# Two heads' score products in the two halves of the array, and the queries' transfers on ScalarE's queue

**Trace summary.** One profiled execution on the slowest core, in us unless ns is written; L12 is line 12 of the kernel. 1 busy time (PEld: TensorE's weight loads), 2 busy tenths in 40 slices (PEclk: granted clock), 3 DMA queues, 4 the chain that ended last, 5 costly groups with the idle time before them and its releaser, 6 DMA issues. The chain is left out here.

```text
span 573.7 us, 10395 instructions; the slowest of 8 cores (563.4 to 573.7 us)
## 1 busy us (share of the span) xinstructions
PE 467.8 (82%) x3521; PEld 400.5 (70%) x3521; DVE 358.1 (62%) x1176; ACT 247.1 (43%) x483; POOL 203.9 (36%) x208
## 2 busy tenths in 40 slices
PE   4199987798896599988899927789999796899990
PEld 3199975666665389965699925668877585579990
DVE  3768966677763656867246537858786347644643
ACT  2158723465563147723334312445545441433330
POOL 4864937001003505626336646111000012043660
PEclk9998989899998588985999977999999998699996
DMA  7312211543400000009211430524310000111114
GB/s 211 107 54 74 59 32 43 142 113 89 95 2 1 0 2 1 1 17 269 64 29 37 121 106 1 150 78 108 109 38 1 1 2 0 37 29 29 45 40 119
DMA packets 40489, 35.26 MB, mean 61 GB/s; under 512 B 5775, under 2 KB 36771, under 8 KB 40438
## 3 DMA queue, kind: packets, MB, share of 16 engines
q1 hardware_dynamic: 36278, 29.36, 18.9%
q0 software_dynamic: 2048, 4.20, 2.5%
q10 hardware_dynamic: 2112, 1.05, 0.6%
HBM read 23.58 MB, written 10.49 MB: 59 GB/s over the span
## 5 line engine op out<-in xcount | busy, mean ns | idle before, releaser
L917 DVE CUSTOM_DVE_ANT_0 ec_sums<-ec_ps_s,k_within 128x256 f32<-128x256 f32 x128 | 48.1, 421 | 18.4 <-PE ec_ps_s L1106 17.4
L1302 ACT ACTIVATE ec_pT<-ec_ps_t 128x512 f32<-128x512 f32 x64 | 38.2, 598 | 40.5 <-PE ec_ps_t L1128 39.0
L911 DVE TENSOR_REDUCE b_mx<-b_ps_s 128x2 f32<-128x512 f32 x64 | 42.3, 686 | 19.2 <-PE b_ps_s L1106 19.2
L1302 ACT ACTIVATE b_pT<-b_ps_t 128x512 f32<-128x512 f32 x64 | 37.0, 597 | 28.9 <-PE b_ps_t L1119 28.3
L1119 PE MATMUL b_ps_t<-b_qm,b_kz 128*128 128x256 f32 x128 | 36.9, 326 | 5.2 <-DVE b_qm L925 2.2
L1119 PE MATMUL ec_ps_t<-ec_qm,ec_kz 128*128 128x256 f32 x128 | 37.0, 320 | 3.6 <-DMA ec_qs<-q_stack 2.5
L1119 PEld LDWEIGHTS b_ps_t<-b_qm,b_kz 128*128 128x128 f32 x128 | 24.1, 196 | 14.4 <-ACT b_pT L1302 6.3
L1106 PE MATMUL b_ps_s<-b_kz,b_qs 128*128 128x256 f32 x128 | 33.1, 297 | 0.3 <-ACT b_qs L1336 0.3
L1106 PE MATMUL ec_ps_s<-ec_kz,ec_qs 128*128 128x256 f32 x128 | 32.0, 285 | 1.1 <-issue 0.8
L1645 POOL TENSOR_SCALAR c_spread<-k_time,c_tg_sum 65x256 fp32r<-65x256 f32 x16 | 19.8, 1246 | 34.1 <-DVE c_tg_sum L1784 21.4
L1119 PEld LDWEIGHTS ec_ps_t<-ec_qm,ec_kz 128*128 128x128 f32 x128 | 23.4, 189 | 11.8 <-ACT ec_pT L1302 5.0
(11 more groups left out here) (605 smaller groups left out, 1418.8 us busy)
## 6 DMA issues: line engine op xcount, KB each, us to landing
k_rawstack<-in_L_ffn_w SPq DMA_DIRECT2D x12, 256.0 KB, 3.3
k_routed<-in_L_ffn_routed_up SPq DMA_DIRECT2D x8, 256.0 KB, 6.7
k_routed<-in_L_ffn_routed_down SPq DMA_DIRECT2D x8, 256.0 KB, 7.6
b_kz<-k_stack SPq DMA_DIRECT2D x24, 64.0 KB, 2.3
b_qs<-q_stack SPq DMA_DIRECT2D x6, 256.0 KB, 3.6
ec_kz<-k_stack SPq DMA_DIRECT2D x24, 64.0 KB, 2.0
ec_qs<-q_stack SPq DMA_DIRECT2D x6, 256.0 KB, 2.8
k_va<-in_c_sel SPq DMA_DIRECT2D x2, 512.0 KB
```

What stands on the lines that cost most here:

```text
L911: ins = dve.tensor_reduce(mx[:, u, :], ps_s[:, head % 3, :, :], AX.X, ALU.max)
L917: ins = dve.tensor_tensor_reduce(sums[:, head % 2, c, :], ps_s[:, head % 3, c, :], dist["within"][:, c, :], 1.0, LOWEST, ALU.add, ALU.max, ...
L1302: act.activation(pT[:, head % (QUADS * HG), :, :], ps_t[:, head % 2, :, :], ACT.Exp, scale=SM_SCALE).then_inc(sem["probs"], 1)
```

**Old kernel.**

| what | value |
|---|---|
| time of the profiled execution | 575.61 us |
| its span, slowest core | 573.7 us |
| PE busy | 467.8 us (82%) |
| DVE busy | 358.1 us (62%) |
| ACT busy | 247.1 us (43%) |
| POOL busy | 203.9 us (36%) |
| granted TensorE clock, from 360 to 440 us and from 130 to 180 us | 1.00 |
| one output copy on ACT (L1308, first attention, mean) | 379 ns |

**Task.**

```python
# first layer
q, k, v = split(x @ W_qkv.T)               # 16 heads of 8
scores = einsum('bhik,bhjk->bhij', q, k) / sqrt(8)
out = einsum('bhij,bhjk->bhik', softmax(scores), v)
...
# second layer
S = einsum('bthd,buhd->btuh', q, k) - dist_scale * abs(pos_t - pos_u)
S = where(mask_uh, -inf, S) / sqrt(8)
A = einsum('btuh,buhd->bthd', softmax(S, axis=2), v)
```

**Change tried.** The keys' tile now holds two heads side by side, one in the upper and one in the lower 64 rows; the products of scores and turned scores contract over 64 rows. Two heads are issued together in every second slot, with the products of the halves in alternation, and the waits for buffers are those of the pair. The order of heads within a group of four becomes 0, 2, 1, 3. The rows of a stack are ordered so that one transfer writes two terms. ScalarE's queue takes the queries' transfers, ScalarE copies the values, their bias is added by a product of TensorE, and GpSimd normalises the second batch before it zeroes the third keys' tile.

```diff
...
-        kz = [n_.sb(f"kz{b}", [P, GH, HG, SEQ], F32R) for b in range(3)]
+        kz = [n_.sb(f"kz{b}", [P, GH, 2, SEQ], F32R) for b in range(3)]
...
+        def place_of(head):
+
+            n, i = divmod(head, UNIT)
+            g, i = divmod(i, HG)
+            return n, g, (0, 2, 1, 3)[i]
...
+        def half_rows(h):
+            return slice(h // 2 * P // 2, (h // 2 + 1) * P // 2)
...
+                sp.dma_start(terms_of(stacks["k"])[:, 0:2, :], ch[:, 1, :].bitcast(F32).unsqueeze(1).to_broadcast([P, 2, SEQ])).then_inc(sem["stack_k"], 16)
+                sp.wait_ge(sem["c_lo"], 2 * m + 1)
+                sp.dma_start(terms_of(stacks["k"])[:, 2, :], cl[:, 1, :].bitcast(F32)).then_inc(sem["stack_k"], 16)
...
+            pool.wait_ge(sem["rstd"], 2)
+            normalise(1)
             zero_keys(2)
-            pool.wait_ge(sem["rstd"], 2)
...
-                if head >= 3:
-                    pe.wait_ge(sem["max"], head - 2)
+                if head + 1 >= 3:
+                    pe.wait_ge(sem["max"], head + 1 - 2)
 
             def scores(head, c):
-                n, i = divmod(head, UNIT)
-                g, h = divmod(i, HG)
-                ins = pe.matmul(ps_s[:, head % 3, c, :], qs[n % 2][:, g, c * P:(c + 1) * P], kz[n % 3][:, g, h, :], start=True, stop=True)
+                n, g, h = place_of(head)
+                rows = half_rows(h)
+                ins = pe.matmul(ps_s[:, head % 3, c, :], qs[n % 2][rows, g, c * P:(c + 1) * P], kz[n % 3][rows, g, h % 2, :], start=True, stop=True)
...
                 if head >= 2:
-                    pe.wait_ge(sem["probs"], head - 1)
+                    pe.wait_ge(sem["probs"], head)
 
             def scores_turned(head, c):
-                n, i = divmod(head, UNIT)
-                g, h = divmod(i, HG)
-                ins = pe.matmul(ps_t[:, head % 2, c, :], kz[n % 3][:, g, h, c * P:(c + 1) * P], qm[n % 2][:, g, :],
+                n, g, h = place_of(head)
+                rows = half_rows(h)
+                ins = pe.matmul(ps_t[:, head % 2, c, :], kz[n % 3][rows, g, h % 2, c * P:(c + 1) * P], qm[n % 2][rows, g, :],
                                 start=c == 0 or dist is None, stop=dist is None)
...
                 for c in range(CH):
-                    ins = pe.matmul(ps_o[:, 1, c * D:(c + 1) * D], xT[:, c * P:(c + 1) * P], W["v"][:, :], start=True, stop=True)
+                    dst = ps_o[:, 1, c * D:(c + 1) * D]
+                    if W["bv"] is not None:
+                        pe.matmul(dst, W["one"][0:1, 0:1].to_broadcast([1, P]), W["bv"][0:1, :], start=True, stop=False)
+                    ins = pe.matmul(dst, xT[:, c * P:(c + 1) * P], W["v"][:, :], start=W["bv"] is None, stop=True)
...
-                if 0 <= turned < NHEADS:
+                if s % 2 == 0 and 0 <= turned < NHEADS:
                     turned_wait(turned)
-                if 0 <= s < NHEADS:
+                if s % 2 == 0 and 0 <= s < NHEADS:
                     scores_wait(s)
-                for c in range(CH):
-                    if 0 <= turned < NHEADS:
-                        scores_turned(turned, c)
-                    if 0 <= s < NHEADS:
-                        scores(s, c)
-                if 0 <= turned < NHEADS and dist is not None:
-                    distances_turned(turned)
+                if s % 2 == 0 and 0 <= turned < NHEADS:
+                    for c in range(CH):
+                        for head in (turned, turned + 1):
+                            scores_turned(head, c)
+                if s % 2 == 0 and 0 <= s < NHEADS:
+                    for c in range(CH):
+                        for head in (s, s + 1):
+                            scores(head, c)
+                if s % 2 == 0 and 0 <= turned < NHEADS and dist is not None:
+                    for head in (turned, turned + 1):
+                        distances_turned(head)
...
+            def load_queries(n):
+                act.wait_ge(sem["stack_q"], 16 * 2 * (n // 2))
+                act.wait_ge(sem["qm"], n - 1)
+                act.dma_start(qs[n % 2][:, :, :].bitcast(F32), all_rows_of_unit(stacks["q"], n)).then_inc(sem["q_landed"], 16)
+
+            def fill_values(m):
+                act.wait_ge(sem["proj_v"], m + 1)
+                if m >= 2:
+                    act.wait_ge(sem["pv"], (m - 1) * G)
+                v_in = ps_o[:, 1, 0:CH * D].rearrange("p (c h d) -> p c h d", c=CH, d=HD)
+                act.activation(va[m % 2][:, :, :, 0:HD], v_in, ACT.Copy).then_inc(sem["va"], 1)
...
+                    stack_queries(m)
+                if (m := batch_at(s, Q_REST_AT)) and m > 0:
+                    stack_rest_of_queries(m)
+                for i in range(2):
+                    if (m := batch_at(s, Q_LOAD_AT[i])) and m > 0:
+                        load_queries(2 * m + i)
+                if (m := batch_at(s, V_AT)) is not None:
+                    fill_values(m)
...
```

More of the change, by code:

```diff
@@ L40 @@
 HW = P // HG
-ROW_M, ROW_MASK, ROW_DIST = 3 * HD, 3 * HD + 2, 3 * HD + 3
+TERMS = 3
+ROW_M, ROW_M_REST, ROW_MASK, *ROW_DIST = (4 * i + TERMS for i in range(7))
 EPS = 1e-5
@@ L57, in shape_constants @@
     cols[:, 0] = r == ROW_MASK
-    cols[:, 1] = (r == ROW_M) | (r == ROW_M + 1)
+    cols[:, 1] = (r == ROW_M) | (r == ROW_M_REST)
     sel = np.zeros((P, 2, 2, HEADS, HW), np.float32)
-    for which, rest_term in ((0, 2), (1, 1)):
+    for which, rest_term in ((0, 1), (1, 2)):
         for term in range(3):
@@ L66, in shape_constants @@
                 for h in range(HEADS):
-                    sel[h * HD + d, which, int(term == rest_term), h, term * HD + d] = 1
+                    sel[h * HD + d, which, int(term == rest_term), h, (TERMS + 1) * d + term] = 1
     sel = sel.reshape(P, 4 * HEADS * HW)
@@ L80, in shape_constants @@
     rows[AUG_U] = sign * t
-    aug[AUG_T, 0, :, ROW_DIST:ROW_DIST + 2] = 1
-    aug[AUG_U, 1, :, ROW_DIST + 2:ROW_DIST + 4] = 1
+    aug[AUG_T, 0, :, ROW_DIST[0:2]] = 1
+    aug[AUG_U, 1, :, ROW_DIST[2:4]] = 1
     for h in range(HEADS):
@@ L742, in attention @@
     SPREAD = len(K_AT)
-    TERMS = ((0, 0, 1), (0, 1, 0))
+    Q_REST_AT, Q_LOAD_AT = -8, (-5, 3)
     PV_AT, OT_AT = 15, 16
@@ L782, in half, with index_of @@
         return slice(n % 2 * GH, (n % 2 + 1) * GH)
+    def place_of(head):
+        n, i = divmod(head, UNIT)
+        g, i = divmod(i, HG)
+        return n, g, (0, 2, 1, 3)[i]
+    def index_of(head):
+        n, g, h = place_of(head)
+        return n % 2 * UNIT + g * HG + h
+    def half_rows(h):
+        return slice(h // 2 * P // 2, (h // 2 + 1) * P // 2)
     with ExitStack() as ctx:
@@ L832, in rows_of_unit, with terms_of @@
             return stack[n % 2 * UNIT:(n % 2 + 1) * UNIT, :, :].rearrange("(g h) r t -> h r g t", h=HG)
+        def terms_of(stack):
+            return stack.rearrange("h (d s) t -> (h d) s t", s=TERMS + 1)
         def all_rows_of_unit(stack, n):
@@ L845, in begin_stack, with stack_keys @@
                 sp.dma_start(all_rows_of_unit(stacks["k"], n), ks[n][:, :, :].bitcast(F32)).then_inc(sem["stack_k_begun"], 16)
[L846 to L851, removed]
+            def stack_keys(m):
                 if m == 1:
-                    sp.wait_ge(sem["stack_k_begun" if j else "stack_q_begun"], 16 * SPREAD)
+                    sp.wait_ge(sem["stack_k_begun"], 16 * SPREAD)
                 else:
[L855 to L863, removed]
+                    sp.wait_ge(sem["kz"], 16 * HG * (2 * m - 1))
+                sp.wait_ge(sem["c_hi"], 2 * m + 1)
+                sp.dma_start(terms_of(stacks["k"])[:, 0:2, :], ch[:, 1, :].bitcast(F32).unsqueeze(1).to_broadcast([P, 2, SEQ])).then_inc(sem["stack_k"], 16)
+                sp.wait_ge(sem["c_lo"], 2 * m + 1)
+                sp.dma_start(terms_of(stacks["k"])[:, 2, :], cl[:, 1, :].bitcast(F32)).then_inc(sem["stack_k"], 16)
             def place_keys(n):
@@ L867, in place_keys @@
                 if n >= SPREAD:
-                    sp.wait_ge(sem["stack_k"], 16 * 3 * (n // 2))
+                    sp.wait_ge(sem["stack_k"], 16 * 2 * (n // 2))
                 if n >= 3:
@@ L873, in place_keys @@
                     src = rows_of_unit(stacks["k"], n)[h] if n >= SPREAD else ks[n][rows, :, :].bitcast(F32)
[L874 to L879, removed]
+                    sp.dma_start(kz[n % 3][rows, :, h % 2, :].bitcast(F32), src).then_inc(sem["kz"], 16)
             begin_stack(0)
@@ L885, in _ @@
             for m in range(1, BATCH):
-                for j in (1, 0):
-                    stack_projection(m, j)
+                stack_keys(m)
                 for n in (2 * m, 2 * m + 1):
                     place_keys(n)
-                    load_queries(n)
         @block.vector
@@ L902, in split_maxima @@
                 dve.wait_ge(sem["neg"], n + 1)
-                dve.scalar_tensor_tensor(ms[:, :, heads, ROW_M + 1], m_in, -1.0, hi, ALU.mult, ALU.subtract).then_inc(sem["lo"], 1)
```

(59 more changed lines are left out.)

**Estimate beforehand.** The prediction took TensorE's in-order stream to set the pace where the change acts. From 577 us it took 8 (first attention), 2.5 (second) and 1 (entries), summing to 565.5; it predicted 566 us, range 556 to 580.

**Effect.** New time over old: 1.0142, so slower.

The changed kernel takes 585.1 us (median of 4 runs, 582.42 to 586.94) beside 576.53 us of the kernel before (median of 4 runs); the ratio is 1.0142, 95% interval 1.0091 to 1.0192. It is 1.4% slower, where 1.9% faster was forecast. In some executions of any of these kernels the cores of one die get a lower clock and the time is some per cent longer: the ratios leave these executions out, and the times in us are medians of all of them.

The account below looks back on a forecast made before the run.

Parts of the forecast that it names:

- the halves work at once: Both attentions, a pair's score and turned-score products: two heads in the array's halves could cut issue from 0.46 to 0.23 us a head.
- stray work: First attention's loop: small extra work beyond products, exponentials and output copy, raising 0.93 us a head to 1.01.
- the loop: Both attentions: a pair waits for both earlier exponentials, 1.66 us a pair in the first and 2.12 in the second.
- The spans that the prediction started from: Score starts, taken as 72.7 us in the first attention and 80.8 us in the second, for 64 heads each.
- the second attention's loop: Scores and one head's distance products precede the exponential: 2.12 us a pair, 1.22 a head taken, saving 2.5 us.
- the two entries: Entries of both attentions: ScalarE-queued queries, earlier second-batch normalising and fewer stack writes take about 1 us off.
- The named danger: Both attentions: halves run one after the other and ScalarE waits for transfers, giving 583 us; slower by over 1%: 0.17.

**Why the prediction was wrong.**

**Main cause.** The change was forecast to take 11.5 us off (566 us, range 556 to 580) and added 8.2 (577 x 0.0142). The main cause is that a pair of heads holds both buffers of the turned scores, so TensorE starts the next pair only when both exponentials have ended. Products and exponentials, which overlapped between two heads before, now run in turn. With the old issue by heads and whole-array products, but all other parts of the change, the kernel took 0.9922 of the time before; with pairs added it took 1.0441. That is 30 us for the pairing, of which some 6 may be clock. Letting the pair's products work in the two halves of the array then brought it to 1.0142 and returned 17 us. So the 8.2 us are 29.9 for pairs, less 17.2 for halves and 4.5 for the rest. The pairing also makes the scores wait for two of three buffers at once; on core 0 of the changed kernel that wait ended last for 1.7 us in the first attention and never in the second, the wait for an exponential for 6.7 and 8.5 us. No run separates the two.

**Right: the halves work at once.** The prediction put a pair's turned and score products at 0.46 us of issue instead of 0.92, and said that it was not shown. The trace shows 0.66 us instead of the 1.06 of the same pairs over 128 rows, and the products of the two halves start at most 0.003 us apart. The freed time is real, but more was lost to the new waits. The Trainium skill, "TensorEngine Tiling (Array Packing)", section "PSUM Bottleneck", says that packing speeds up the products and not the emptying of PSUM, which may become the bottleneck. The trace agrees: the exponential that empties it takes 0.60 us as before.

**Wrong, the step that failed: "stray work" as a small addition.** That a pair waits for both exponentials and that nothing overlaps between them was foreseen; the loop was priced too low. It was to save 8 us in the first attention and 2.5 in the second; the first got 3.6 us shorter, with its entry, and the second 10.9 us longer. The prediction built it from the first turned product, two exponentials and an output copy, and rounded it up by 0.08 and 0.06 us a head for everything else, 9 us in the two attentions. ScalarE's work for a new batch falls between the two exponentials: a wait for the projection products, two copies (0.84 us) and the issue of a transfer (0.52 us). The next pair starts later by it. In three units (eight heads each) out of eight the gap to the next head grows by about 2.1 us: it is 3.2 for 1.07 us in the first attention and 3.75 for 1.65 in the second, and before head 8 it is 3.26 and 3.45 us, so 12 us in the two attentions for this work alone. From the first turned products to the last the attentions took 65.7 and 89.1 us (medians); 31 pairs at the bare loop's 1.67 us (1.95 with an output copy) and 2.35 us (2.62) would take 56.1 and 77.0. So everything else cost 21.7 us, of which some 5.5 may be the clock (below), where 9 were allowed. With this work, the output copies and the turned inputs' copies put behind the second exponential, and the queries' transfers on SyncE's queue, the kernel took 0.9970 of the time before, 10 us less than as changed. This is the direct test of the cause. It also shows the limit: in the second attention the pair with the projection still took 3.21 us instead of 2.35, as TensorE's own projection and value products (1.03 and 1.07 us) stand in it. The spans that the prediction started from, 72.7 and 80.8 us, are 72.8 and 80.9 in its rows, which changes nothing.

**Wrong in size: the second attention's loop.** It was put at 2.12 us a pair, 2.50 with an output copy. The trace has 2.35 and 2.62 at full clock, some 5.6 us more over 32 pairs. In the first attention the loop was right: 1.67 and 1.95 us, where 1.66 and 2.04 were put. From a pair's first turned product to its first exponential it takes 1.20 us (377.74 to 378.94 us on core 0) instead of the 0.98 assumed. The first distance product after the 64-row products starts 0.2 us behind the last of them and the second 0.22 us behind the first, where products of one shape follow at 0.12. The Trainium skill, "TensorEngine Tiling (Array Packing)", section "Key Properties", says that a change of tiling mode drains the engine. The trace agrees, with about 0.1 us lost on each side of the first product; in the run with pairs over 128 rows, which has no such change, both starts follow at 0.12. So in the units without a projection the second attention gains nothing: eight heads (from heads 24, 40 and 48 on) took 10.0, 10.4 and 10.8 us after, and 9.6, 10.4 and 10.8 before. In the first attention they took 7.4, 7.4 and 7.6 instead of 8.6, 8.8 and 9.0 us, and 8.3, 8.3 and 8.2 with neither pairs nor halves; there the forecast gain exists, and the stalls eat most of it: the stage is 3.6 us shorter, where 8 were forecast.

**Missed: the clock.** The prediction left TensorE's clock out of its sum without a reason. In the second attention's entry the half clock lasts 17.1 us after and 3.4 before (medians). What that costs can be read between cores of the changed kernel: cores 0 to 2 had 24.7 to 24.9 us of it and took 116.9 to 117.0 us for the stage, cores 4, 6 and 7 had 10.2 and took 112.7 to 112.9. That is 4.2 us for 14.6, or 0.29 us for each us, so by this estimate 4.0 of the 10.9 us lost there are the clock. The first attention had 10.3 us of half clock instead of 5.1, another 1.5 us by the same rate. The stretches of core 0 and core 7 in the changed kernel (the third number from the end is the granted clock; core 0's row first):

```profile
350.00:360.00 10.00, 7.64 (x32) 5.41 (x32) 6.22 (x32) 1.53 (x3) 0.00 (x0) 0.50 0.55 166
...
350.00:360.00 10.00, 8.07 (x54) 6.15 (x54) 6.75 (x30) 5.03 (x9) 6.18 (x8) 1.00 0.19 60
```

**Under-sized: the rest of the change.** One us was given to the two entries. All parts without pairs and halves together measured 0.9922, 4.5 us (1.4 to 7.6 by the interval); the first attention's stage took 83.4 for 89.7 us. The long gap before head 3 of it, 2.97 us before, is 0.66 us in that run. By the order of the program this is where TensorE turns the second batch's input, which GpSimd now normalises earlier; that part alone was not tried.

**The named danger was another one.** The prediction feared 583 us if the halves ran one after the other. The time came out near that, but the halves did their work.

**What to carry to other kernels.**

When two units of work are issued as one, count the buffers by pairs: two buffers and pairs are single buffering, and what the consumer does between the two halves of a pair then delays the next pair. Before packing an array, ask whether the array's time or the turn-around to the consumer sets the pace, and put the consumer's side work behind the second half of the pair. An ablation that keeps the pairing and takes away only the packing separates the two at once; here they were +30 and -17 us.

**What the runs showed of the hardware that was not expected.**

Products over 64 rows, issued one head at a time, left TensorE at half clock while it was busy 40.00 of 40.00 us in two stretches of core 0: 98 us of half clock in the second attention (median; 42 to 178 a core), and 686.5 us for the kernel. The products were 0.23 us apart, where they follow at 0.12 at full clock. The run that differs from it only in contracting over 128 rows, with zeros in the keys' added rows, had 5.3 us of half clock and took 576.2 us. The padding that looked like waste was worth 110 us there.

The Trainium skill, "TensorE: Matmul & The Clock Gate", section "What's actually happening", says that the clock follows how busy the engine has been. By that rule alone a TensorE that is busy all the time should be at 2.4 GHz. These rows differ, and the measurement decides: the engine was busy in them and stayed at 1.2 GHz. With pairs over the two halves there were 10 to 25 us of half clock in the second attention, and the rest of the stage ran at full clock. Why the entry of that stage stays longer at half clock with pairs, also with 128 rows (13.7 us beside 5.3), was not settled.
